# The first short piece of the far sums of shells 9, 10 and 11 folded into one VectorE operation

### What is the reference?

```python
HW = jnp.einsum('bnf,fo->bno', H, W)
A_norm = jax.nn.relu((A + A.T) * 0.5)
D = jnp.sum(A_norm, axis=1)
D_safe = jnp.where(D > 0, D, 1.0)
d_inv_sqrt = jnp.where(D > 0, D_safe ** (-0.5), 0.0)
DAD = d_inv_sqrt[:, None] * A_norm * d_inv_sqrt[None, :]
L_norm = jnp.eye(N) - DAD
out = relu(jnp.einsum('nm,bmo->bno', L_norm, HW))
x = layernorm(x + out, axis=-1)
```

### Which lines change?

One constant changes. `far_sums` of shells 9, 10 and 11 now takes the branch that adds the whole row at once; the first tile's own addition and the wait on `head_added` between the two are gone. The wait of `far_part_sum` for shell 15 counts with the constant. Shells 4 to 8 can't take the branch, as their diagonal is elsewhere.

```diff
-WHOLE = 12
+WHOLE = 9
```

### What does the profiler show before the change?

One profiled execution on the slowest core, in us unless ns is written; L12 is line 12 of the kernel. 1 busy time (PEld: TensorE's weight loads), 2 busy tenths in 40 slices (PEclk: granted clock), 3 DMA queues, 4 the chain that ended last, 5 costly groups with the idle time before them and its releaser, 6 DMA issues.

```text
span 94.9 us, 1148 instructions; the slowest of 8 cores (92.5 to 94.9 us)
## 1 busy us (share of the span) xinstructions
PE 69.0 (73%) x336; PEld 53.6 (57%) x336; DVE 62.8 (66%) x143; ACT 57.3 (60%) x131; POOL 16.4 (17%) x33
## 2 busy tenths in 40 slices
PE   0030066287999999879099999999999999999000
PEld 0020065085476665257078888888888788898000
DVE  0022073497395694936999999999898406399970
ACT  6030018929709889990979995466587335547960
POOL 3000000201000103020022022102644000415750
PEclk9999999999999999999985999999999999999955
DMA  1999999999999999999999999999610000002026
GB/s 21 299 238 305 287 336 317 330 340 342 329 335 350 323 349 306 332 329 354 331 340 360 299 345 355 349 328 282 227 72 4 0 0 0 0 7 111 0 113 219
DMA packets 5909, 22.68 MB, mean 239 GB/s; under 512 B 656, under 2 KB 1296, under 8 KB 4880
## 3 DMA queue, kind: packets, MB, share of 16 engines
q1 hardware_dynamic: 5904, 22.61, 72.8%
HBM read 21.56 MB, written 1.05 MB: 238 GB/s over the span
## 4 chain that ended last, share of the span: by engine, by line
DMA 39%; PE 38%; DVE 7%; SPq 4%; ACT 4%; POOL 3%; issue 1%; POOLq 1%; DVEq 0%; ACTq 0%
DMA shells<-in_adj 39%; PE psum L675 23%; PE psum L681 11%; SPq L282 3%; PE psum L725 3%; DVE far_sum L490 2%; POOL rstd L326 2%; DVE shells L520 2%; ACT shells L384 2%; PE psum L662 1%; ACT far_sum L424 1%; SPq L286 1%; DVE stats L594 1%; POOLq L103 1%; ACT xh L351 1%
## 5 line engine op out<-in xcount | busy, mean ns | idle before, releaser
L675 PE MATMUL psum<-S_hi,xh 128*128 128x512 f32 (+1 forms) x60 | 22.5, 379 | 0.1
L675 PE MATMUL psum<-S_lo,xh 128*128 128x512 f32 (+1 forms) x60 | 21.2, 364 | 0.0
L309 POOL TENSOR_TENSOR d<-degree,mhalf 128x1 f32<-128x1 f32 x16 | 9.7, 607 | 61.7 <-DVE degree L530 32.5
L681 PE MATMUL psum<-S_hi,xl 128*128 128x512 f32 (+1 forms) x60 | 16.3, 358 | 0.0
L668 PE MATMUL psum<-S_own,xd 128*128 128x512 f32 (+1 forms) x40 | 15.8, 541 | 0.0
L397 ACT ACTIVATE psum<-psum 128x512 f32<-128x512 f32 x12 | 7.0, 584 | 12.9 <-PE psum L630 12.9
L630 PE MATMUL psum<-ident,far_sum 128*128 128x128 f32 x48 | 8.8, 350 | 7.8 <-DVE far_sum L490 7.8
L675 PEld LDWEIGHTS psum<-S_hi,xh 128*128 128x128 f32 x60 | 11.9, 198 | 1.8 <-issue 0.3
L675 PEld LDWEIGHTS psum<-S_lo,xh 128*128 128x128 f32 x60 | 11.9, 199 | 1.4
L630 PEld LDWEIGHTS psum<-ident,far_sum 128*128 128x128 f32 x48 | 7.5, 182 | 9.0 <-DVE far_sum L490 8.8
L490 DVE TENSOR_TENSOR far_sum<-shells 128x512 f32<-128x512 f32 x12 | 7.6, 687 | 7.4 <-DMA shells<-in_adj 7.4
(11 more groups left out here) (51 smaller groups left out, 80.3 us busy)
## 6 DMA issues: line engine op xcount, KB each, us to landing
shells<-in_adj SPq DMA_DIRECT2D x4, 1536.0 KB, 16.8
X<-in_x SPq DMA_DIRECT2D x9, 256.0 KB, 13.8
X<-in_x SPq DMA_DIRECT2D x6, 320.0 KB, 17.8
shells<-in_adj SPq DMA_DIRECT2D x2, 896.0 KB, 14.7
shells<-in_adj SPq DMA_DIRECT2D x1, 1408.0 KB, 17.0
shells<-in_adj SPq DMA_DIRECT2D x1, 1280.0 KB, 16.2
shells<-in_adj SPq DMA_DIRECT2D x1, 1152.0 KB, 18.5
shells<-in_adj SPq DMA_DIRECT2D x2, 512.0 KB, 9.7
```

What stands on the lines that cost most here:

```text
L309: pool.tensor_tensor(d[:, k:k + 1], degree[:, k:k + 1], mhalf[:, 0:1], ALU.pow).then_inc(d_ready, 1)
L675: pe.matmul(Y[u], xh[:, n % XRING, b * F:(b + 1) * F], S[:, n, t0 * P:t1 * P], start=False, stop=False)
L681: return pe.matmul(Y[u], xl[:, n % XRING, b * F:(b + 1) * F], S_hi[:, n, t0 * P:t1 * P], start=False, stop=(m == T - 1))
```

### How long did it take before?

| | before |
|---|---|
| time, median of 3 runs | 96.96 us (96.67 to 100.47) |
| time of the profiled execution | 96.66 us |
| its span, slowest core (3) | 94.9 us |
| spans of the 8 cores | 92.5 to 94.9 us |
| PE, DVE, ACT, POOL busy | 69.0, 62.8, 57.3, 16.4 us |
| DMA | 22.68 MB, mean 239 GB/s |

### What did the forecast say?

The prediction took TensorE to bound the slowest core, so the 0.5 us of VectorE time saved summed to 0 at the end there, with up to 0.3 us where other cores set the time: 96.8 us, range 96.2 to 97.4.

### Did it help?

Change in run time: +1.6%.

| | before | changed |
|---|---|---|
| time, median of 4 runs each | 97.17 us (96.67 to 100.47) | 98.40 us (97.70 to 98.95) |
| ratio of the changed kernel to the kernel before | | 1.0165, 95% interval 1.0097 to 1.0233 |
| profiled execution, span of its slowest core | 94.9 us (core 3) | 97.2 us (core 5) |
| GpSimd's powers, busy, mean of one | 9.7 us, 607 ns | 11.5 us, 718 ns |

The change made the kernel slower.

The account below looks back on a forecast made before the run.

Parts of the forecast that it names:

- What bounds TensorE's stretch: Slowest core from 58 us on: TensorE is busy throughout, its only wait from 44 us on being 2.3 us, before 49 us.
- The VectorE time saved: Additions of shells 9 to 11: 1.27 us in two pieces against 1.09 us whole, 0.18 us saved for shell 9, 0.5 us by shell 12.
- The step that failed: Shells 9 to 14: degrees, xh and xl come sooner by the VectorE time saved, up to 0.5 us.
- The way to slower: Fewer gaps keep TensorE's granted clock low longer: a second stretch at 0.81 costs about 1.7 us, giving 98.6 us.
- The range: Whole kernel: 96.2 to 97.4 us around 96.8 us, with chance 0.95 for within 2%, 0.03 for slower by over 2%.

### Why was the prediction wrong?

**The main cause of the outcome.** In the changed kernel a whole VectorE addition, 0.81 to 1.09 us long, begins up to 0.2 us before GpSimd's power (degree to the -1/2) of the shell before, and the power doesn't end until about 0.4 us after the addition's end. It took 1.33, 1.19 and 1.06 us in place of 0.55 for shells 8, 9 and 10, so xh, which ScalarE scales by this power and TensorE multiplies, came late. On the five cores of the profiled execution whose shell 8 had the long power TensorE waited 0.7 to 1.0 us near 60 us, where the kernel before waited at most 0.2 us unless x itself was late. After that TensorE had no lead: on core 5 it began with the xh of shells 9 and 10 0.14 us after each was ready, as with that of shell 8, in gaps mostly too short for the list of waits. From the start of shell 8's products to that of shell 12's it was 13.1 us there and had been 12.6. Together this made the stretch from shell 8's degree to TensorE's last product 1.4 us longer on cores where no transfer was late. With the whole additions kept and a useless 0.28 us one put ahead of each, the powers were 0.55 us again and the kernel took 0.9966 of the time before; without that piece it took 1.011 of it. With the additions as before and only xh held back, by useless ScalarE copies of about the same length, it took 1.0139 of it.

**What bounds TensorE's stretch.** The prediction said that TensorE bounds the slowest core from 58 us on and waits for nothing. That was read rightly from the trace of before, but for that core alone and at its 3.04, 2.77 and 2.53 us from degree to degree. It gave no margin, and there was hardly one: TensorE takes 3.0 to 3.1 us for the products of a far shell, and five other cores of the same execution waited 0.17 to 0.20 us for shell 8's xh. When the distance between degrees grew to about 3.5, 3.3 and 3.0 us, TensorE could no longer run ahead of them.

**The VectorE time saved.** The prediction put it at 0.18 us for shell 9. It was 0.19 us: the whole addition took 1.08 us where the two pieces had taken 1.27 us. This held, and was worth nothing.

**The step that failed.** "Degrees, xh and xl of shells 9 to 14 come up to that much sooner." They came later: by 0.5 us for shell 9's degree, 1.0 us for shell 10's and 1.5 us for shell 11's and those behind it, counted from shell 8's (core 5 after against core 3 before). The step took VectorE's stream as all that a degree goes through, and left out the power between degree and xh as if its length were fixed. The page of before had the sign of it: a mean of 607 ns for the 16 powers where the usual one took 549 ns, the long ones being those beside the additions that were whole already, 0.93 us beside 512 columns. The accounts close, taking core 3 before and core 5 after. A power goes on through xh and ScalarE's sum of the next shell to that shell's degree. That leaves the slack. ScalarE's sums had ended 0.39, 0.23 and 0.09 us before the degrees of shells 9, 10 and 11 began, and it was about 0.10 us at all three after the change. The powers were 0.78, 0.64 and 0.51 us longer; less the slack used up, 0.29, 0.13 and none, this is 0.49, 0.51 and 0.51 us. The distances between these degrees grew from 3.04, 2.77 and 2.53 us to 3.52, 3.28 and 3.03 us.

**The way to slower.** The prediction named a second stretch at a low granted clock. It wasn't that: from 58 to 84 us every core of the changed kernel ran at 1.00, as before.

**The range.** 96.2 to 97.4 us was too narrow also for the scatter of the kernel's own executions: 25 runs of the kernel before, on another occasion, lay between 96.52 and 98.32 us, median 97.44.

### What carries over to other kernels?

An operation on one engine can be short only because of a gap on another. Before two operations are joined, look at what the other engines begin during the first of them, and sort the small operations by duration: a spread in an operation of fixed size (here 0.55 to 0.96 us for one number per partition on core 3 of the kernel before) is a wait that the view of waits doesn't list. Where a result goes round a ring of engines, what counts is the ring's time, and a delay of one link is paid at each turn once the slack (here 0.1 to 0.4 us) is gone.

### What did the runs show of the hardware?

A GpSimd `tensor_tensor` of one element per partition that started after a VectorE `tensor_tensor` with both inputs in SBUF had begun, by up to 0.2 us, ended about 0.4 us after it: 0.40 to 0.42 us for additions of 0.81, 0.95 and 1.08 us alike. It takes 0.55 us when such an addition begins after it. Started 0.16 us into a 0.28 us addition it takes 0.55 us too, which by itself doesn't tell whether it was held; in the kernel with the ScalarE copies one power started 0.11 us into such a piece, took 0.59 us and ended 0.41 us after it.
The Trainium skill, page "SBUF — State Buffer", section "SBUF: two separate sides", says that VectorE and GpSimd share a pair of SBUF ports, and that a VectorE operation with two SBUF inputs and a GpSimd operation that reads SBUF lock each other out for the whole instruction, the one that starts first winning. By that rule the powers end only behind the addition that was begun before them, and the trace agrees.

In the other direction the trace doesn't agree, and the measurement decides. Where the power started first, at 57.61 us, VectorE's addition began at 57.90, inside the power's 0.55 us, and took 1.09 us, its usual time. With the useless piece ahead it was the same: the whole addition began at 56.59 us, while the power ran until 56.99, and took 1.09 us. Whether that is because the power holds the ports for only a part of the span that the profile shows was not tried.

VectorE's `scalar_tensor_tensor` can hold GpSimd up as well. On core 2 of the kernel before, the last power started 0.12 us into one, and ended at 71.39 us, 0.41 us after its end at 70.98 (VectorE's row, then GpSimd's):

```profile
70.23 0.75 DVE L461 SCALAR_TENSOR_TENSOR xl<-X,d,xh 128x512 fp32r<-128x512 f32 x1
```

```profile
70.35 1.04 POOL L309 TENSOR_TENSOR d<-degree,mhalf 128x1 f32<-128x1 f32 x1 [1.06 <-DVE degree L540]
```

But which operation begins first in the profile doesn't settle it alone. The small `scalar_tensor_tensor` of 0.37 us that writes into `S_own` began 0.04 to 0.05 us before a power twice on every core, and that power took 0.55 us each time. A whole addition that began 0.04 us before its power, on core 7 of the changed kernel, did hold it: that power took 1.46 us. What makes the two differ was not tried.
